# A selective-scan loop on one NeuronCore: a quarter of the d*u operand by DMA and Pool, the rest one step ahead on VectorE, the channel sums four steps behind

### What does this kernel compute?

```
def step(h, inp):
    u_t, d_t, B_t, C_t = inp
    dA = jnp.exp(d_t[..., None] * As)
    h = h * dA + (d_t * u_t)[..., None] * B_t[:, :, None, :]
    y = jnp.einsum('bkcn,bkn->bkc', h, C_t)
    return (h, y)
```

### What does the change do?

The 1024 columns of d*u*B are cut into the first 768 (WIDE) and the last 256.

- du's last 256 columns of each direction are stored to DRAM (scan_du) right behind d's store, and each step has a second spread by DMA, 128x256 into du_sp, four buffers. It stands behind the spread of d on SP's queue and waits for POOL's part of four steps before.
- POOL multiplies du_sp by the last 256 columns of Bb into dBu (part). The order on POOL is part(n+1), then hC(n).
- PE spreads only 768 columns (512 and 256 into banks 4 and 5) with one semaphore for both, and waits once, for DVE's product of the step before.
- DVE makes one product of 768 columns instead of two of 512, and makes it for step n+1 ahead of scan n. Each scan also waits for POOL's part.
- PE adds step n-4 behind the spread of step n, instead of n-2. ACT's copy of the first 24 sums moves from step 25 to step 27.
- dBu and hC have three buffers instead of two.

```
             @block.gpsimd
+                def part(n):
+                    if n % NG == 0:
+                        pool.wait_ge(bc_sb, 2 * (n // NG) + 1)
+                    pool.wait_ge(spread_du[n % NSP], 16 * (n // NSP + 1))
+                    if n >= 3:
+                        pool.wait_ge(scanned, n - 2)
+                    pool.tensor_tensor(dBu[:, n % 3, WIDE:T], du_sp[:, n % NSP, :], Bb[:, which(n), WIDE:T], ALU.mult).then_inc(dBu_part, 1)
+
+                part(0)
                 for n in range(N - 1):
+                    part(n + 1)
                     pool.wait_ge(scanned, n + 1)
-                    if n >= 2:
-                        pool.wait_ge(y_added, n - 1)
-                    pool.tensor_tensor(hC[:, n % 2, :], hs[:, n % 2, :], Cb[:, which(n), :], ALU.mult).then_inc(weighted, 1)
+                    if n >= 3:
+                        pool.wait_ge(y_added, n - 2)
+                    pool.tensor_tensor(hC[:, n % 3, :], hs[:, n % 2, :], Cb[:, which(n), :], ALU.mult).then_inc(weighted, 1)
...
+                def wide(n):
                     if n % NG == 0:
                         v.wait_ge(bc_sb, 2 * (n // NG) + 1)
-                    for half in range(NHALF):
-                        v.wait_ge(du_bc, NHALF * n + half + 1)
-                        v.tensor_tensor(dBu[:, n % 2, half * BANK:(half + 1) * BANK], ps[:, 4 + half, :],
-                                        Bb[:, which(n), half * BANK:(half + 1) * BANK], ALU.mult).then_inc(dBu_done, 1)
-                    v.wait_ge(dBu_done, NHALF * (n + 1))
+                    v.wait_ge(du_bc, n + 1)
+                    if n >= 3:
+                        v.wait_ge(scanned, n - 2)
+                    v.tensor_tensor(dBu[:, n % 3, 0:WIDE], banks(4, 6)[:, 0:WIDE], Bb[:, which(n), 0:WIDE], ALU.mult).then_inc(dBu_done, 1)
+
+                wide(0)
+                for n in range(N):
+                    if n + 1 < N:
+                        wide(n + 1)
+                    v.wait_ge(dBu_done, n + 1)
+                    v.wait_ge(dBu_part, n + 1)
                     v.wait_ge(dA_done, n + 1)
...
+                    if g == 0:
+                        sync.wait_ge(stored_du[n // NG], 16)
+                    if n >= NSP:
+                        sync.wait_ge(dBu_part, n - NSP + 1)
+                    rows = du_dram[which(n), g * CG:(g + 1) * CG, :]
+                    sync.dma_start(du_sp[:, n % NSP, :], rows.unsqueeze(0).broadcast_to([NS, CG, L])).then_inc(spread_du[n % NSP], 16)
...
-                    for half in range(NHALF):
-                        if n >= 1:
-                            pe.wait_ge(dBu_done, NHALF * (n - 1) + half + 1)
-                        pe.matmul(ps[:, 4 + half, :], sel[:, n % NG, :], du[:, n // NG, half * BANK:(half + 1) * BANK],
-                                  start=True, stop=True).then_inc(du_bc, 1)
+                    if n >= 1:
+                        pe.wait_ge(dBu_done, n)
+                    for at, end in ((0, BANK), (BANK, WIDE)):
+                        mm = pe.matmul(banks(4, 6)[:, at:end], sel[:, n % NG, :], du[:, n // NG, at:end], start=True, stop=True)
+                    mm.then_inc(du_bc, 1)
...
-                    if n >= 2:
-                        add(n - 2)
+                    if n >= BEHIND:
+                        add(n - BEHIND)
```

More of the change, by code:

```diff
@@ L240, in scan_layer @@
         d_dram = nc.dram_tensor("scan_d", (KD, DI, T), F32, kind="Internal").ap()
+        du_dram = nc.dram_tensor("scan_du", (KD, DI, L), F32, kind="Internal").ap()
         S = lambda n: ctx.sem(f"l1_{n}")
@@ L253, in scan_layer @@
         stored = [S(f"stored{k}") for k in range(KD)]
+        stored_du = [S(f"stored_du{k}") for k in range(KD)]
         spread_d = [S(f"spread_d{j}") for j in range(NSP)]
+        spread_du = [S(f"spread_du{j}") for j in range(NSP)]
+        dBu_part = S("dBu_part")
         started, dA_done, du_bc, dBu_done, scanned, weighted, y_added, y_out, weighted_last = (
@@ L262, in scan_layer @@
         N = 2 * STEPS
+        WIDE = T - L
+        BEHIND = 4
         banks = lambda a, b, rows=P: ps[0:rows, a:b, :].rearrange("p a b -> p (a b)")
@@ L405, in scan_layer @@
         d_sp = ctx.sb("d_sp", [P, NSP, T])
-        dBu = ctx.sb("dBu", [P, 2, T])
+        du_sp = ctx.sb("du_sp", [P, NSP, L])
+        dBu = ctx.sb("dBu", [P, 3, T])
         hs = ctx.sb("hs", [P, 2, T])
-        hC = ctx.sb("hC", [P, 2, T])
+        hC = ctx.sb("hC", [P, 3, T])
         ysum = ctx.sb("ysum", [DI, 2, T])
@@ L431, in store, with store_du @@
                     sync.dma_start(d_dram[ORDER[i]], dd[:, i, :]).then_inc(stored[i], 16)
+                def store_du(i):
+                    sync.wait_ge(du_ready, i + 1)
+                    sync.dma_start(du_dram[ORDER[i]], du[:, i, WIDE:T]).then_inc(stored_du[i], 16)
                 def spread(n):
@@ L440, in spread @@
                     sync.dma_start(d_sp[:, n % NSP, :], rows.unsqueeze(0).broadcast_to([NS, CG, T])).then_inc(spread_d[n % NSP], 16)
+                    if g == 0:
[4 more added lines that the diff above has]
+                    sync.dma_start(du_sp[:, n % NSP, :], rows.unsqueeze(0).broadcast_to([NS, CG, L])).then_inc(spread_du[n % NSP], 16)
                 store(0)
+                store_du(0)
                 for n in range(NSP):
@@ L446, in _ @@
                     store(i)
+                    store_du(i)
                 for n in range(NSP, N):
@@ L489, in _ @@
                     v.tensor_tensor(du[:, i, :], dd[:, i, :], xc[:, k % 2, :], ALU.mult).then_inc(du_ready, 1)
-                for n in range(N):
+                def wide(n):
                     if n % NG == 0:
                         v.wait_ge(bc_sb, 2 * (n // NG) + 1)
-                    for half in range(NHALF):
-                        v.wait_ge(du_bc, NHALF * n + half + 1)
-                        v.tensor_tensor(dBu[:, n % 2, half * BANK:(half + 1) * BANK], ps[:, 4 + half, :],
-                                        Bb[:, which(n), half * BANK:(half + 1) * BANK], ALU.mult).then_inc(dBu_done, 1)
-                    v.wait_ge(dBu_done, NHALF * (n + 1))
+                    v.wait_ge(du_bc, n + 1)
[8 more added lines that the diff above has]
+                    v.wait_ge(dBu_part, n + 1)
                     v.wait_ge(dA_done, n + 1)
@@ L501, in _ @@
                     step = 1 if forward(n) else -1
-                    v.tensor_tensor_scan(hs[:, n % 2, ::step], dA(n)[:, ::step], dBu[:, n % 2, ::step], 0.0,
+                    v.tensor_tensor_scan(hs[:, n % 2, ::step], dA(n)[:, ::step], dBu[:, n % 3, ::step], 0.0,
                                          ALU.mult, ALU.add).then_inc(scanned, 1)
@@ L505, in _ @@
                 v.wait_ge(scanned, N)
-                v.wait_ge(y_added, N - 2)
+                v.wait_ge(y_added, N - 3)
                 for half in range(NHALF):
                     at = slice(half * BANK, (half + 1) * BANK)
-                    v.tensor_tensor(hC[:, n % 2, at], hs[:, n % 2, at], Cb[:, which(n), at], ALU.mult).then_inc(weighted_last, 1)
+                    v.tensor_tensor(hC[:, n % 3, at], hs[:, n % 2, at], Cb[:, which(n), at], ALU.mult).then_inc(weighted_last, 1)
                 for half in range(NHALF):
@@ L598, in _ @@
                         integer(w, i)
-                    if n == STEPS + 1:
+                    if n == STEPS + BEHIND - 1:
                         act.wait_ge(y_added, STEPS)
@@ L661, in add @@
                             pe.wait_ge(weighted_last, half + 1)
-                        mm = pe.matmul(ps[0:DI, 6 + half, :], selT[:, n % NG, :], hC[:, n % 2, half * BANK:(half + 1) * BANK],
+                        mm = pe.matmul(ps[0:DI, 6 + half, :], selT[:, n % NG, :], hC[:, n % 3, half * BANK:(half + 1) * BANK],
                                        start=(n == STEPS), stop=(m == STEPS - 1))
@@ L665, in add @@
                             mm.then_inc(y_added, 1)
-                for n in range(N + 2):
+                for n in range(N + BEHIND):
                     if n < N:
@@ L672, in _ @@
                         direct()
-                    if n == STEPS + 2:
+                    if n == STEPS + BEHIND:
                         pe.wait_ge(y_out, 1)
-                    if n >= 2:
-                        add(n - 2)
+                    if n >= BEHIND:
+                        add(n - BEHIND)
                 for t in range(NT):
```

### Where does the old version spend its time?

How to read it: one execution, slowest core, us unless ns; L and a number is a source line. 1 busy time by engine, 2 the same in 40 slices (tenths; PEclk the granted TensorE clock), 3 DMA queues, 4 the chain that set the end, 5 groups by cost and what they waited for, 6 DMA issues and landing times. The chain is left out here.

```text
span 1064.3 us, 17931 instructions
## 1 busy us (share of the span) xinstructions
PE 895.1 (84%) x6186; PEld 593.8 (56%) x6186; DVE 809.3 (76%) x1719; ACT 581.4 (55%) x983; POOL 492.1 (46%) x499
## 2 busy tenths in 40 slices
PE   8769999995989977666778758999999978857995
PEld 3323333334559942223335337898889955657995
DVE  6479999997476358999996688678888677484666
ACT  2765455330357635676776444677667337256662
POOL 0006666664026607785872002367777600015773
PEclk8889999998899976555555768999999989879998
DMA  5067666533000046000000046499998178112564
GB/s 136 1 179 184 168 164 170 148 73 88 2 1 2 2 133 137 1 1 1 0 1 2 0 130 176 141 260 265 253 270 245 59 207 216 52 21 67 184 221 158
DMA packets 73018, 120.19 MB, mean 113 GB/s; under 512 B 24704, under 2 KB 47632, under 8 KB 72928
## 3 DMA queue, kind: packets, MB, share of 16 engines
q1 hardware_dynamic: 68080, 108.85, 38.5%
q0 software_dynamic: 4848, 10.20, 2.8%
HBM read 90.83 MB, written 19.40 MB: 104 GB/s over the span
## 5 line engine op out<-in xcount | busy, mean ns | idle before, releaser
L463 POOL TENSOR_TENSOR hC<-hs,Cb 128x1024 f32<-128x1024 f32 x47 | 110.8, 2358 | 126.6 <-DVE hs L502 126.6
L502 DVE TENSOR_TENSOR_SCAN hs<-ps_l,dBu 128x1024 f32<-128x1024 f32 x48 | 109.9, 2290 | 2.8 <-ACT ps_l L594 1.2
L662 PE MATMUL ps_l<-hC,selT 128*96 128x512 f32 x192 | 93.3, 609 | 1.5 <-POOL hC L463 1.5
L594 ACT ACTIVATE ps_l<-d_sp,Am 128x1020 f32<-128x1020 f32 x48 | 53.5, 1115 | 71.5 <-DVE hs L502 71.3
L647 PE MATMUL ps_l<-du,sel 96*128 96x512 f32 x192 | 90.5, 593 | 1.4 <-DVE dBu L495 1.4
L2175 POOL DMA_INDIRECT scratch_y<-m_o,m_xg x42 | 69.1, 1644 | 9.6 <-issue 9.6
L786 POOL TENSOR_TENSOR n_Pl<-n_PT,n_Ph 128x352 f16<-128x352 f32 x48 | 40.8, 854 | 66.1 <-ACT n_Ph L914 48.7
L2238 DVE TENSOR_TENSOR m_h_lo<-m_h,m_h_hi 128x512 f16<-128x512 f32 x62 | 42.8, 691 | 35.4 <-POOL m_h_hi L2152 32.3
L1771 PE MATMUL ps_l<-q_xi,identh 128*128 128x512 f16 x48 | 28.6, 596 | 48.5 <-POOL q_qi L1265 25.2
L2568 PE MATMUL ps_m<-m_wd_hi,m_h_hi 128*128 128x192 f16 x248 | 62.6, 252 | 5.8 <-DVE m_h_lo L2238 3.6
L2152 POOL CAST m_h_hi<-m_h 128x512 f16<-128x512 f32 x50 | 40.8, 815 | 55.1 <-DVE m_h L2227 55.0
(11 more groups left out here) (595 smaller groups left out, 3008.5 us busy)
## 6 DMA issues: line engine op xcount, KB each, us to landing
d_sp<-scan_d SPq DMA_DIRECT2D x48, 512.0 KB, 4.6
m_sta<-in_m_ua SPq DMA_DIRECT2D x25, 512.0 KB, 4.4
m_stb<-in_m_ub SPq DMA_DIRECT2D x50, 256.0 KB, 5.7
m_std<-in_m_dn SPq DMA_DIRECT2D x25, 384.0 KB, 6.8
gw_dn_in<-gw_dn SPq DMA_DIRECT2D x10, 576.0 KB
scratch_x<-zero SPq DMA_DIRECT2D x1, 4416.0 KB, 16.5
m_xg<-scratch_x SPq DMA_DIRECT2D x21, 193.0 KB, 5.9
gw_dn_in<-in_g_dn SPq DMA_DIRECT2D x5, 576.0 KB, 9.9
```

What stands on the lines that cost most here:

```text
L463: pool.tensor_tensor(hC[:, n % 2, :], hs[:, n % 2, :], Cb[:, which(n), :], ALU.mult).then_inc(weighted, 1)
L502: v.tensor_tensor_scan(hs[:, n % 2, ::step], dA(n)[:, ::step], dBu[:, n % 2, ::step], 0.0, ALU.mult, ALU.add).then_inc(scanned, 1)
L594: act.activation(dst[:, :, o:o + L - 1], d_sp[:, n % NSP, :].rearrange("p (b t) -> p b t", t=L)[:, :, o:o + L - 1], ACT.Exp, scale=Am[:, c ...
L662: mm = pe.matmul(ps[0:DI, 6 + half, :], selT[:, n % NG, :], hC[:, n % 2, half * BANK:(half + 1) * BANK], start=(n == STEPS), stop=(m == ST ...
```

### What were the times without the change?

| | us |
|---|---|
| median of 3 executions | 1062.25 |
| lowest, highest | 1059.97, 1064.69 |
| the profiled execution | 1066.19 |
| its span, first to last instruction | 1064.3 |

### Faster or slower?

New time over old: 0.9858, so faster.

| | before | after |
|---|---|---|
| median of 5 executions, us | 1063.96 | 1047.26 |
| lowest, highest | 1059.97, 1066.46 | 1044.90, 1054.50 |
| profiled execution, us | 1066.19 | 1054.50 |
| span of it | 1064.3 | 1052.6 |

The ratio is 0.9858, with a 95% interval of 0.9818 to 0.9898: 1.4% faster, 16.7 us between the medians. Timed once more beside the experiments (c0_again, 6 executions), the ratio was 0.9819 (0.9786 to 0.9852), 1045.17 us. The forecast was 1051.9 us in a range of 1042.5 to 1059.0. The direction and the range hold; the gain is 16.7 to 19.9 us where 10.4 were forecast. The mechanism was that of rival B, not that of the forecast: DVE sets the step, and not POOL.

The account below looks back on a forecast made before the run. DVE was taken as full at 3.51 us a step, PE close behind at 3.43; POOL would bound next at 3.25. Start +1.5, 46 steps of -0.254 and end -0.2 made -10.4: 1051.9 us, range 1042.5 to 1059.0.

Parts of the forecast that it names:

- rival B: Loop: POOL is cheaper than thought, so DVE and PE bound at 3.07 us a step; -18.7 us, 1043.6; chance 0.14.
- DVE: Steady step on DVE: scan slot 2.21 plus one 768-column product's slot 0.86, 3.07 us instead of 3.51.
- PE: Steady step on PE: sum 1.715 plus shorter spread 1.286, 3.07 us with handing over, instead of 3.43; weight loads hidden.
- POOL's part: New 256-column float32 product on POOL in each step: 0.725 us, expected between 0.64 and 0.80.
- POOL's gaps: Between POOL's instructions in a step: two gaps of 0.085 us add 0.17, giving POOL 3.25 us a step.
- any engine but POOL sets the distance of two scans: Loop: sign that the forecast of POOL as bound at 3.25 us a step is wrong.
- A's sum: Loop: POOL bounds at 3.16 to 3.33 us a step, 1047.8 to 1055.6 us, predicted 1051.9; chance 0.62.
- The start: Start of the loop: scan 0 begins at 75.55 instead of 74.05 behind PE's second spread and its product, +1.5 us.
- The risk: PE's clock: with PE idle some 5 to 8% of a step, half clock would make it 6 us; chance 0.02.
- The end: End of the loop: the last sums end 6.0 us after hC(46) starts, where it was 6.2; -0.2 us.
- DMA: DMA engines in the loop: du's spread 0.4 us, together 2.4 us in a step of 3.25, hidden, zero on the path.
- Rival C: Loop: a wait replaces the removed one; step 3.53 us and +2.5 us, or 3.39 and -3.9; chance 0.15.

Follow-up runs that it names:

- e7_order_alone: Kernel before the change with only the new order and three buffers, no part on POOL and no second transfer: 1062.33 us, ratio 0.9985.
- e5_part320: Changed kernel with POOL's part at 320 columns instead of 256 and DVE's product at 704: 1050.44 us, ratio 0.988 to the kernel before.
- e9_du_dma_x3: Changed kernel with each step's spread of du run three times into three sets of buffers: 1069.42 us, ratio 1.0055 to the kernel before.
- e12_fresh_waits: Changed kernel with POOL's two products of a step made to wait for each other's results: 1055.26 us, ratio 0.9919 to the kernel before.
- e1_fill: Changed kernel with the direct term's matmuls run three times more in the first steps: 1044.34 us, ratio 0.9806 to the kernel before.
- e8_no_du_dma: Changed kernel with du's spread by DMA only for the first four steps, output not the scan's: 1045.17 us, ratio 0.9823.

### Why was the prediction right, and where it missed?

**DVE: right.** Slots of 2.21 and 0.86 were forecast for scan and product; they are 2.19 and 0.85. The product of 768 over two banks costs what its columns say (0.935 us).

**PE: right.** 3.43 and 3.07 were its numbers; e7_order_alone runs at 3.44, and with three quarters of a spread PE needs 3.01 and is no obstacle at 3.05. The short records' weight loads stay hidden.

**POOL's part: right.** 0.725 us was forecast from the line through the rows of 384 and 1024 columns, and 725 ns is the mean of 48. The Trainium skill's figure (GPSIMD Engine Reference, section 3.1), which is that of an addition and not of a product, had led to an estimate of 0.75, and the page's advice to keep such work on VectorE did not hold here, where VectorE was the full engine.

**POOL's gaps: the step that failed.** "Two of 0.085 make 0.17" made POOL the bound at 3.25. Where POOL's waits are met early, its two products overlap instead. From start to start they cost 2.31 us (e5_part320) and 0.69 (e9_du_dma_x3), where their lengths are 2.358 and 0.725. So the term of +0.17 measured -0.08: POOL needs 3.00 us a step, and DVE's 3.045 bounds. That is 0.2 us a step between forecast and result, 9.4 over 46 steps, of which the clock's dip took 1.9 back. The prediction's own sign of being wrong, "any engine but POOL sets the distance of two scans", has come: its time lies in the range because the range took in rival B, and not because A's sum held.

The 0.08 from scan to hC, the third of the gaps that I took, is a hand-over of a fresh result, and e12_fresh_waits shows that such waits bring 0.08 between POOL's own products too. For the two gaps of the earlier trace rows that explanation fails. In the kernel the instruction at 510.76 (L1255) waits for ACT's `shifted`, and the one at 511.48 (L1265) for DVE's `diff`:

```profile
506.95 0.78 ACT L1616 ACTIVATE q_lt<-ps_l,q_kf 128x512 f16<-128x512 f32 x1
508.59 1.08 DVE L1443 TENSOR_SCALAR q_xi<-q_lt,q_nm,q_kf 128x256 f16<-128x256 f16 x2
510.08 0.78 ACT L1616 ACTIVATE q_lt<-ps_l,q_kf 128x512 f16<-128x512 f32 x1
```

The ACT instruction at 510.08 was not done at 510.76, so it was the one before it that raised `shifted`, at 506.95 + 0.78 = 507.73, 3.0 us ahead. The `diff` was raised at 508.59 + 1.08 = 509.67, 1.8 us ahead, and PE's `rest`, for which L1265 waits too, earlier still. Gaps of 0.08 and 0.11 stand there even so. They belong to other instructions (TENSOR_SCALAR, float16), and what makes them stays open: no run tests it. What is shown is that they do not carry over to the loop's two products. The trace before held a case without a gap as well, a few lines further on, in the same stage:

```profile
512.34 0.62 POOL L1282 TENSOR_SCALAR q_e<-q_qi 128x512 int16<-128x512 f16 x1
512.91 0.74 POOL L1250 COPY q_qkb<-q_qk 128x256 bf16<-128x256 bf16 x2
513.64 0.58 POOL L1238 TENSOR_SCALAR q_pj<-q_pj,q_rc 128x384 f32<-128x384 f32 x1
```

512.34 + 0.62 is 512.96 and the copy starts at 512.91. Rival B said that the gap would shrink where waits are met early, and priced it: 3.07 a step, -18.7 us. In the loop it was right. It was given 0.14, because "each gap in rows 6 is 0.08 or more". B's sum, with the step of 3.045 instead of 3.07 (-1.1) and the clock's dip (+1.9), is -17.9; the loop gave -17.8.

**The start: right to 0.1 us.** Scan 0 was forecast at 75.55 and began at 75.59, hC(0) at 77.95 and began at 77.95. That the times agree so closely is in part luck: from first spread to scan 0, 5.32 us were forecast and it takes 5.44, here and in c0_again, where all of it lies 1.5 us earlier. What is missing is the clock. The risk was named, but for the whole loop, at 5 to 8% idle, where it stayed at 1.00. It fell in the first steps, where PE has spreads alone: the forecast's own account of the start held that idle time and did not read it as a risk. Price 1.9 us, as e1_fill shows.

**The end: right.** 6.0 us from hC(46) to the join were forecast, 6.1 measured.

**DMA: right on the path, low in the share.** Zero on the path is what e8_no_du_dma measured. The share was forecast near 0.8 and is 0.90 to 0.99, since a spread of du took 0.46 to 0.55 us and not 0.4, and the shorter step asks for the weights and for d more often. The room left was smaller than I thought.

**Rival C** did not come about: the part took 0.725 us and no hand-over grew. Even with the fresh waits of e12_fresh_waits the step is 3.24, A's own number, and not C's 3.36 or more.

### What carries over to other kernels?

When an engine is to run without slack, its instructions are priced from start to start, on instructions of the same kind, and at a place where waits are met as early as they will be in the new order; a gap read between other instructions need not be there. Where no such place exists, a run that puts the waits in shows what they cost. Work is moved to where the two engines' lines cross, and moving the cut by a quarter of its size to either side tells whether they do. A pipeline that is made deeper leaves TensorE with less to do in its first steps, and its granted clock is to be read there, not only in the steady state.

### What did the hardware show?

- POOL: of two float32 products of two tensors (1024 and 256 columns) each starts 0.03 to 0.05 us before the listed end of the one ahead where its waits were met early (e5_part320, e9_du_dma_x3), and 0.08 us behind it where it waits for that one's result (e12_fresh_waits). Between the float16 instructions of the earlier trace rows gaps of 0.08 and 0.11 stood although the waits had been met 3.0 and 1.8 us before.
- TensorE's granted clock fell to 0.50 after idle times of 1.05 and 1.49 us in front of two spreads with short work between them, while DVE and POOL worked on; filling these with repeated matmuls kept it at 1.00. In the steady state of the changed kernel, with PE's work at 3.01 of 3.05 us, it stayed at 1.00.
- DMA engines at a share of 0.99 for 42 us cost the loop nothing: it took 141.98 us at that share and at 0.81 (e8_no_du_dma). At 1.06, with three spreads of du a step, most steps were 0.4 us longer and five far more (e9_du_dma_x3).
